# Adjacency matrix loaded by whole 1 MB tiles, and a mask ring of six halves, in a masked attention kernel

## The chip, the cores and the metric

The kernel runs on one core of a Trainium2 chip. The metric is the device time in microseconds of that core; the time before is the median of three runs.

## The reference

The inputs are `x` (6144 x 128), an adjacency matrix `adj` (6144 x 6144, int32, 0 or 1), `input` (6144 x 128) and `weight` (128 x 128). What is computed, cut to what matters:

```
anchor_adj = einsum('md,de,ne->mn', x, weight, input)      # M x N scores
scores = where(adj > 0, anchor_adj, -2**32 + 1)
out = softmax(scores / 0.07, axis=1) @ input
return layernorm(x + out)                                  # over the 128 columns
```

So every score is computed, the mask decides which of them count, and all 151 MB of `adj` have to be read.

## The kernel before

**Tiling.** The 6144 rows are cut into 12 groups of four row tiles of 128 rows. The 6144 columns are cut into three thirds of 2048 columns. A unit is one group by one third; a tile is one of the four row tiles of a unit, 128 x 2048 scores. There are 144 tiles (12 in a group), and each tile is handled as two halves of 1024 columns, called pairs in the code because a half is a pair of 512-column score blocks. So there are 288 halves, numbered m = 2n and m = 2n + 1 for tile n: the even and the odd half.

**The work of one tile.** SP (SyncE) issues all transfers. It loads the two halves of `adj` (L233, 512 KB each) into a ring of five halves. POOL (GpSimd) turns a half of int32 into a bf16 mask in two instructions: it clamps it to 0 or 1 (L287), which frees the `adj` buffer and is counted by the semaphore `clamped`, and then makes 0 or -2^100 of it (L289), counted by `mask_ready`. The masks lie in a ring of eight halves. PE (TensorE) computes the scores of a half into one of two PSUM buffers S (L411 to L413). DVE (VectorE) adds the mask, writes the scores to SBUF and takes the row maximum (L621); that frees both S and the mask, and is counted by `s_used`. DVE then sets the bias (L631), and ACT (ScalarE) does the exponential of the tile (L489).

**The second product.** The probabilities are wanted transposed and as a pair of float16 numbers, high and low. Of the four row tiles, two are transposed by PE into PSUM T (L388), and ACT and DVE make high and low of it (L502, L646). The other two go by way of `rows`: ACT writes the high part (L512), DVE the low part (L656, a 128 x 1024 instruction, counted by `row_low_ready`), and a DMA transpose issued by SP (L241) puts them into `pT`. PE then does the products with the values (L429 to L431), counted by `pv_done`.

**The order.** Every engine runs one program written out by steps t: a tile takes four steps. On DVE a half m is masked at t = 2m - 18, and the low part of the rows of tile C is written at t = 4C - 7, that is in the step after that of the odd half 2C + 5. So on DVE the order is always: L621 of the odd half, L646, L631, then L656, with some short work between. At the start of an iteration n (a tile) SP issues the load of tile n and then the transpose of tile n - 8. POOL makes the mask 2n, waits until the low rows of tile n - 6 are written, and makes the mask 2n + 1:

```
make_mask(2 * n)
wait(pool, row_low_ready, n - 5)
make_mask(2 * n + 1)
```

Some short DVE work stands at fixed places in every group: the row sums (L683 to L691), the merge (L671), the residual (L699), the statistics (L704, L705) and the fall of the maximum (L637). PE's score block of a half waits until the half two before it has been read out of S (`s_used`), L403.

Of the kernel before, what the change touches and what calls it, by code (L numbers as in the profile page):

```python
# [5 lines left out]
P = 128  # L6
# [26 lines left out]
def wait(eng, sem, value):  # L33
    if value > 0:
        eng.wait_ge(sem, value)


def build(nc, x, adj, inp, weight, out):
# [5 lines left out]
    TILES = 4  # L44
    THIRDS = 3
    CH = 512
    COLS = N // THIRDS
# [10 lines left out]
    LEAD_IN = STEPS + 4  # L58
    KB = N // CH
    K_EARLY = 4  # L60
    P_RING, ROW_RING, ADJ_RING, X_RING = 3, 3, 5, 3

# [15 lines left out]
    with ctx:  # L80
        def sb(name, shape, dt):
            return ctx.enter_context(nc.sbuf_tensor(name, shape, dt))
# [5 lines left out]
        v = [sb(f"v_{h}", [P, NB, D], f16) for h in ("high", "low")]  # L88
        qT = [sb(f"qT_{h}", [P, 2, TILES * P], f16) for h in ("high", "low")]
        scores = sb("scores", [P, 2, TILES, COLS], f32)  # L90
        adj_sb = sb("adj_sb", [P, ADJ_RING, HALF], i32)
        mask = sb("mask", [P, 2 * TILES, HALF], bf16)
        rows = sb("rows", [P, ROW_RING, max(BY_DMA), 2, CH], f16)
        pT = sb("pT", [P, P_RING, TILES, 2, BLOCKS, P], f16)
        oT = sb("oT", [P, TILES * P], f32)
# [122 lines left out]
        @block.sync  # L218
        def _(sp):
            def load_x(g):  # L220
                if g >= X_RING:
                    sp.wait_ge(out_ready, TILES * (g - X_RING + 1))
                of = x[g * TILES * P:(g + 1) * TILES * P, :].rearrange("(t p) d -> p t d", p=P)
                sp.dma_start(x_res[:, g % X_RING], of).then_inc(xres_in[g % X_RING], 16)

            def load_adj(m):
                if m >= ADJ_RING:
                    sp.wait_ge(clamped, m - ADJ_RING + 1)
                n, part = divmod(m, 2)
                U, i = divmod(n, TILES)  # L230
                g, h = divmod(U, THIRDS)
                at = h * COLS + part * HALF
                sp.dma_start(adj_sb[:, m % ADJ_RING],  # L233
                             adj[(g * TILES + i) * P:(g * TILES + i + 1) * P, at:at + HALF]).then_inc(adj_in[m % ADJ_RING], 16)

            def turn_rows(C):
                wait(sp, pv_done, BLOCKS * (C - P_RING + 1))
                D = BY_DMA[C % CHUNKS]
                sp.wait_ge(row_high_ready, C + 1)
                sp.wait_ge(row_low_ready, C + 1)  # L240
                sp.dma_start(pT[:, C % P_RING, 0:D].rearrange("p t h b q -> p (t h b) q"),  # L241
                             rows[:, C % ROW_RING, 0:D].rearrange("p t h c -> p (t h c)"),
                             transpose=True).then_inc(dma_turned[C % P_RING], 16)

            def store(g):
                sp.wait_ge(out_ready, TILES * (g + 1))
                to = out[g * TILES * P:(g + 1) * TILES * P, :].rearrange("(t p) d -> p t d", p=P)
                sp.dma_start(to, o_sb[:]).then_inc(stored, 16)

            sp.dma_start(w_sb[:], weight).then_inc(w_in, 16)  # L250
            load_x(0)
            for j in range(K_PIECES):
                part = slice(K_EDGES[j], K_EDGES[j + 1])
                sp.dma_start(v_raw[:, part], inp.rearrange("(b p) d -> p b d", p=P)[:, part]).then_inc(v_in[j], 16)
            for n in range(N_TILES):
                g, r = divmod(n, THIRDS * TILES)
                if r == 6 and g + 1 < GROUPS:
                    load_x(g + 1)
                if r == 7 and g >= 2:
                    store(g - 2)  # L260
                load_adj(2 * n)
                load_adj(2 * n + 1)
                if n >= 8:
                    turn_rows(n - 8)
            for C in range(N_TILES - 8, N_TILES):
                turn_rows(C)
            store(GROUPS - 2)
            for i in range(0, TILES, 2):
                sp.wait_ge(last_ready, i + 2)
                to = out[((GROUPS - 1) * TILES + i) * P:((GROUPS - 1) * TILES + i + 2) * P, :]  # L270
                sp.dma_start(to.rearrange("(t p) d -> p t d", p=P), o_sb[:, i:i + 2]).then_inc(stored, 16)
            sp.wait_ge(stored, 16 * (GROUPS + 1))

        @block.gpsimd
        def _(pool):
            steps = Steps(pool, pool_step)
            nc.gpsimd.memset(ident[:], 0.0).then_inc(zeroed, 1)
            pool.wait_ge(zeroed, 1)
            nc.gpsimd.affine_select(out=ident[:], in_=ident[:], compare_op=ALU.not_equal, fill=1.0, base=0,
                                    pattern=[[-1, P]], channel_multiplier=1).then_inc(ident_ready, 1)  # L280
            steps.done(nc.gpsimd.memset(half[:], -0.5))

            def make_mask(m):
                pool.wait_ge(adj_in[m % ADJ_RING], 16 * (m // ADJ_RING + 1))
                wait(pool, s_used, m - 2 * TILES + 1)
                half_mask = mask[:, m % (2 * TILES)]
                nc.gpsimd.tensor_scalar(half_mask, adj_sb[:, m % ADJ_RING], 1.0, 0.0, ALU.min, ALU.max).then_inc(clamped, 1)  # L287
                pool.wait_ge(clamped, m + 1)
                nc.gpsimd.tensor_scalar(half_mask, half_mask, BIG, -BIG, ALU.mult, ALU.add).then_inc(mask_ready, 1)  # L289

            def even_rows(g):
                pool.wait_ge(xres_in[g % X_RING], 16 * (g // X_RING + 1))
                pool.wait_ge(x_rec_ready, g + 1)
                if g:
                    pool.wait_ge(turned, turn_of["x", g - 1] + 1)
                for i in range(TILES):
                    last = nc.gpsimd.tensor_scalar(x_even[:, i], x_res[:, g % X_RING, i], x_rec[:, i:i + 1], 1.0,
                                                   ALU.mult, ALU.mult)
                last.then_inc(x_even_ready, 1)

            def normalize(g):
                pool.wait_ge(stats_ready, TILES * (g + 1))
                wait(pool, stored, 16 * g)
                steps.done(nc.gpsimd.tensor_scalar(rstd[:], meanvar[:, :, 1], 1.0, EPS, ALU.mult, ALU.add))
                steps.done(nc.gpsimd.tensor_tensor(rstd[:], rstd[:], half[:], ALU.pow))
                for i in range(TILES):
                    nc.gpsimd.tensor_scalar(o_sb[:, i], x_res[:, g % X_RING, i], meanvar[:, i, 0:1], rstd[:, i:i + 1],
                                            ALU.subtract, ALU.mult).then_inc(out_ready, 1)

            def root_variance(g):  # L310
                pool.wait_ge(stats_ready, TILES * (g + 1))
                steps.done(nc.gpsimd.tensor_scalar(rstd[:], meanvar[:, :, 1], 1.0, EPS, ALU.mult, ALU.add))
                nc.gpsimd.tensor_tensor(rstd[:], rstd[:], half[:], ALU.pow).then_inc(rstd_ready, 1)

            even_rows(0)
            for n in range(N_TILES):
                g, r = divmod(n, THIRDS * TILES)
                if r == 8 and g + 1 < GROUPS:
                    even_rows(g + 1)
                if r == 2 and g >= 2:  # L320
                    normalize(g - 2)
                if n == 1:
                    pool.wait_ge(v_low, K_EARLY)
# [3 lines that stand above are left out]
            normalize(GROUPS - 2)  # L327
            root_variance(GROUPS - 1)
# [224 lines left out]
        def _(dve):  # L553
# [54 lines left out]
            def add_mask(pair):  # L608
                n, part = divmod(pair, 2)
                U, i = divmod(n, TILES)  # L610
                h = U % THIRDS
                dve.wait_ge(s_ready, pair + 1)
                dve.wait_ge(mask_ready, pair + 1)
                if part == 0:
                    before = peak[:, h - 1, i:i + 1] if h else -3e38
                else:
                    dve.wait_ge(s_used, pair)
                    before = half_peak[:, i:i + 1]
                after = half_peak[:, i:i + 1] if part == 0 else peak[:, h, i:i + 1]
                cols = slice(part * 2 * CH, (part + 1) * 2 * CH)  # L620
                nc.vector.tensor_tensor_reduce(out=scores[:, U % 2, i, cols], in0=S[pair % 2][:], in1=mask[:, pair % (2 * TILES)],  # L621
                                               scale=1.0, scalar=before, op0=ALU.add, op1=ALU.max,
                                               accum_out=after).then_inc(s_used, 1)

# [183 lines left out]
```

## Time and profile before

| | us |
|---|---|
| time, median of three runs (lowest, highest) | 966.86 (966.46, 967.79) |
| the profiled execution: its own time | 966.53 |
| its span, first to last instruction | 964.7 |
| outside the span, 966.53 - 964.7 | 1.8 |
| PE busy in the span | 924.5 |
| DVE busy | 875.0 |
| POOL busy | 709.8 |
| ACT busy | 650.5 |
| DMA moved | 237.03 MB, mean 246 GB/s |

Times are read from one profiled execution. A busy engine is one whose instructions are being executed; instructions of SP that only wait or issue transfers are not counted. Where a row names a releaser, it is who ended an idle time of the engine.

### The profile page before, as it was taken

The page shows a single profiled execution, that of the slowest core. Times are in us where ns is not written, and L with a number is a line of the kernel's source. Part 1 is how long each engine was busy: PE and PEld are TensorE (multiplying, and loading weights), DVE is VectorE, ACT ScalarE, POOL GpSimd, SP SyncE. Part 2 cuts the span into 40 slices and gives each one's busy share as a digit, 9 for nine tenths or more (in the row PEclk, how much of TensorE's full clock was granted, in tenths as well). Part 3 has the DMA queues.
Part 4 walks back from the last instruction along what each step waited for, and adds up shares of the span by engine and source line. Part 5 has one row for each costly group of instructions (what it writes and reads, how often), then busy time and mean ns, then how long its engine had stood idle before and what let it go on. Part 6 is the DMA issues. An engine that isn't in the chain of part 4 may idle for free.

```text
span 964.7 us, 15722 instructions
## 1 busy us (share of the span) xinstructions
PE 924.5 (96%) x4926; PEld 508.1 (53%) x4926; DVE 875.0 (91%) x1641; ACT 650.5 (67%) x827; POOL 709.8 (74%) x699
## 2 busy tenths in 40 slices
PE   2789999999999999999999999999999999999995
PEld 1345555555555555555555555555555555555553
DVE  6898899899899899999999999989989989989985
ACT  2676766667666776766776766777666766667772
POOL 2998676976877877877787787687697687787620
PEclk9989999999999999999999999999999999999998
DMA  9699999999999999999999999999999999999953
GB/s 296 195 231 252 264 264 265 237 251 260 237 257 269 242 272 251 253 260 269 258 257 258 259 271 247 253 258 271 268 238 252 268 246 273 264 239 260 201 95 66
DMA packets 360131, 237.03 MB, mean 246 GB/s; under 512 B 304624, under 2 KB 323184, under 8 KB 360048
## 3 DMA queue, kind: packets, MB, share of 16 engines
q1 hardware_dynamic: 360048, 236.03, 101.3%
q8 instruction: 39, 0.64, 0.3%
q14 instruction: 44, 0.36, 0.1%
HBM read 157.35 MB, written 3.15 MB: 166 GB/s over the span
## 4 chain that ended last, share of the span: by engine, by line
PE 77%; DVE 13%; issue 7%; ACT 2%; DMA 0%; DVEq 0%; POOL 0%; POOLq 0%; ACTq 0%; SPq 0%
PE O L429 11%; PE O L431 11%; PE O L430 11%; PE S L411 10%; PE S L413 10%; PE S L412 10%; PE T L388 10%; DVE scores L621 5%; DVE rows L656 3%; DVE acc L671 1%; PE T L395 1%; PE T L369 1%; ACT scores L489 1%; DVE v_low L595 1%; DVE x_res L699 1%
## 5 line engine op out<-in xcount | busy, mean ns | idle before, releaser
L287 POOL TENSOR_SCALAR mask<-adj_sb 128x1024 bf16<-128x1024 int32 x288 | 327.9, 1139 | 179.5 <-DVE rows L656 152.5
L489 ACT ACTIVATE scores<-scores,nbias,e_row 128x2048 f32<-128x2048 f32 x144 | 301.6, 2094 | 149.9 <-DVE nbias L631 149.9
L289 POOL TENSOR_SCALAR mask<-mask 128x1024 bf16<-128x1024 bf16 x288 | 314.5, 1092 | 23.9
L646 DVE SCALAR_TENSOR_TENSOR pT<-T,pT 128x512 f16<-128x512 f32 x288 | 197.6, 686 | 52.5 <-ACT pT L502 47.1
L411 PE MATMUL S<-kT,qT_high 128*128 128x512 f16 x576 | 220.4, 383 | 1.9 <-DVE half_peak L621 1.8
L412 PE MATMUL S<-kT,qT_high 128*128 128x512 f16 x576 | 220.1, 382 | 0.0
L413 PE MATMUL S<-kT,qT_low 128*128 128x512 f16 x576 | 219.8, 382 | 0.0
L429 PE MATMUL O<-pT,v_high 128*128 128x512 f16 x576 | 218.3, 379 | 0.9 <-DVE pT L646 0.6
L431 PE MATMUL O<-pT,v_low 128*128 128x512 f16 x576 | 218.3, 379 | 0.0
L430 PE MATMUL O<-pT,v_high 128*128 128x512 f16 x576 | 218.3, 379 | 0.0
L502 ACT ACTIVATE pT<-T 128x512 f16<-128x512 f32 x288 | 168.3, 584 | 58.9 <-PE T L388 58.9
L656 DVE SCALAR_TENSOR_TENSOR rows<-scores,rows 128x1024 f16<-128x1024 f32 x144 | 186.0, 1292 | 0.0
L621 DVE CUSTOM_DVE_ANT_0 scores<-S,mask,half_peak 128x1024 f32<-128x1024 f32 x144 | 183.7, 1275 | 0.6 <-PE S L413 0.6
L388 PEld LDWEIGHTS T<-ident,scores 128*128 128x128 f32 x1152 | 144.1, 141 | 56.6 <-issue 1.3
L388 PE MATMUL T<-ident,scores 128*128 128x128 f32 x1152 | 173.3, 273 | 0.2 <-ACT scores L489 0.2
L512 ACT ACTIVATE rows<-scores 128x1024 f16<-128x1024 f32 x144 | 150.6, 1046 | 0.0
L621 DVE CUSTOM_DVE_ANT_0 scores<-S,mask,peak 128x1024 f32<-128x1024 f32 x96 | 122.4, 1275 | 0.4 <-PE S L413 0.4
L413 PEld LDWEIGHTS S<-kT,qT_low 128*128 128x128 f16 x576 | 56.7, 99 | 69.1 <-issue 2.0
L429 PEld LDWEIGHTS O<-pT,v_high 128*128 128x128 f16 x576 | 56.4, 98 | 68.1 <-DVE pT L646 0.8
L431 PEld LDWEIGHTS O<-pT,v_low 128*128 128x128 f16 x576 | 56.4, 98 | 68.0
L430 PEld LDWEIGHTS O<-pT,v_high 128*128 128x128 f16 x576 | 56.4, 98 | 66.9
L411 PEld LDWEIGHTS S<-kT,qT_high 128*128 128x128 f16 x576 | 56.7, 99 | 41.7 <-DVE half_peak L621 6.1
(77 smaller groups left out, 587.9 us busy)
## 6 DMA issues: line engine op xcount, KB each, us to landing
adj_sb<-in_adj_dram SPq DMA_DIRECT2D x288, 512.0 KB, 5.0
x_res<-in_x_dram SPq DMA_DIRECT2D x12, 256.0 KB, 3.4
out_dram<-o_sb SPq DMA_DIRECT2D x11, 256.0 KB, 3.3
scores<-in_L_gnn_input_dram SPq DMA_DIRECT2D x3, 768.0 KB, 7.6
pT<-rows SPq DMA_TRANSPOSE x144, 6.9
scores<-in_L_gnn_input_dram SPq DMA_DIRECT2D x1, 512.0 KB, 8.2
scores<-in_L_gnn_input_dram SPq DMA_DIRECT2D x1, 256.0 KB, 6.5
out_dram<-o_sb SPq DMA_DIRECT2D x2, 128.0 KB, 1.8
```

The source lines that it names most:

```text
L287: nc.gpsimd.tensor_scalar(half_mask, adj_sb[:, m % ADJ_RING], 1.0, 0.0, ALU.min, ALU.max).then_inc(clamped, 1)
L289: nc.gpsimd.tensor_scalar(half_mask, half_mask, BIG, -BIG, ALU.mult, ALU.add).then_inc(mask_ready, 1)
L388: last = nc.tensor.transpose(b[:, at:at + P], scores[:, U % 2, D + i, of:of + P], ident[:])
L411: nc.tensor.matmul(b, qT[0][:, g % 2, rows], kT[:, 0, cols], start=True, stop=False)
L412: nc.tensor.matmul(b, qT[0][:, g % 2, rows], kT[:, 1, cols], start=False, stop=False)
L413: last = nc.tensor.matmul(b, qT[1][:, g % 2, rows], kT[:, 0, cols], start=False, stop=True)
L429: nc.tensor.matmul(O[:], v[0][:, n], high, start=(j == 0), stop=False)
L430: nc.tensor.matmul(O[:], v[0][:, n], low, start=False, stop=False)
L431: nc.tensor.matmul(O[:], v[1][:, n], high, start=False, stop=(j == STEPS - 1)).then_inc(pv_done, 1)
L489: nc.scalar.activation(p, p, ACT.Exp, bias=nbias[:, U % 2, i:i + 1], scale=e_row[:, U // THIRDS % 2, i:i + 1], accum_out=sums[:, U % 3, i: ...
L621: nc.vector.tensor_tensor_reduce(out=scores[:, U % 2, i, cols], in0=S[pair % 2][:], in1=mask[:, pair % (2 * TILES)], scale=1.0, scalar=bef ...
L656: nc.vector.scalar_tensor_tensor(out=rows[:, C % ROW_RING, 0:D, 1], in0=scores[:, U % 2, 0:D, j * CH:(j + 1) * CH], scalar=PROB_SHIFT, in1 ...
```

## The change

`adj` is loaded tile by tile: one transfer of 128 x 2048 int32 (1 MB, 8 KB in each partition) instead of two of 128 x 1024, into a ring of three whole tiles (24 KB a partition) instead of five halves (20 KB). The ring of masks goes from eight halves (16 KB a partition) to six (12 KB). The thresholds follow: the load of tile n waits until both halves of tile n - 3 are clamped; the mask m waits for `s_used` of half m - 6 instead of m - 8. The wait of the odd mask for the low rows of tile n - 6 is not touched.

```diff
@@ -58,7 +58,7 @@
     LEAD_IN = STEPS + 4
     KB = N // CH
     K_EARLY = 4
-    P_RING, ROW_RING, ADJ_RING, X_RING = 3, 3, 5, 3
+    P_RING, ROW_RING, ADJ_RING, MASK_RING, X_RING = 3, 3, 3, 6, 3
 
 
 
@@ -88,8 +88,8 @@
         v = [sb(f"v_{h}", [P, NB, D], f16) for h in ("high", "low")]
         qT = [sb(f"qT_{h}", [P, 2, TILES * P], f16) for h in ("high", "low")]
         scores = sb("scores", [P, 2, TILES, COLS], f32)
-        adj_sb = sb("adj_sb", [P, ADJ_RING, HALF], i32)
-        mask = sb("mask", [P, 2 * TILES, HALF], bf16)
+        adj_sb = sb("adj_sb", [P, ADJ_RING, COLS], i32)
+        mask = sb("mask", [P, MASK_RING, HALF], bf16)
         rows = sb("rows", [P, ROW_RING, max(BY_DMA), 2, CH], f16)
         pT = sb("pT", [P, P_RING, TILES, 2, BLOCKS, P], f16)
         oT = sb("oT", [P, TILES * P], f32)
@@ -223,15 +223,14 @@
                 of = x[g * TILES * P:(g + 1) * TILES * P, :].rearrange("(t p) d -> p t d", p=P)
                 sp.dma_start(x_res[:, g % X_RING], of).then_inc(xres_in[g % X_RING], 16)
 
-            def load_adj(m):
-                if m >= ADJ_RING:
-                    sp.wait_ge(clamped, m - ADJ_RING + 1)
-                n, part = divmod(m, 2)
+            def load_adj(n):
+                if n >= ADJ_RING:
+                    sp.wait_ge(clamped, 2 * (n - ADJ_RING + 1))
                 U, i = divmod(n, TILES)
                 g, h = divmod(U, THIRDS)
-                at = h * COLS + part * HALF
-                sp.dma_start(adj_sb[:, m % ADJ_RING],
-                             adj[(g * TILES + i) * P:(g * TILES + i + 1) * P, at:at + HALF]).then_inc(adj_in[m % ADJ_RING], 16)
+                sp.dma_start(adj_sb[:, n % ADJ_RING],
+                             adj[(g * TILES + i) * P:(g * TILES + i + 1) * P, h * COLS:(h + 1) * COLS]
+                             ).then_inc(adj_in[n % ADJ_RING], 16)
 
             def turn_rows(C):
                 wait(sp, pv_done, BLOCKS * (C - P_RING + 1))
@@ -258,8 +257,7 @@
                     load_x(g + 1)
                 if r == 7 and g >= 2:
                     store(g - 2)
-                load_adj(2 * n)
-                load_adj(2 * n + 1)
+                load_adj(n)
                 if n >= 8:
                     turn_rows(n - 8)
             for C in range(N_TILES - 8, N_TILES):
@@ -281,10 +279,12 @@
             steps.done(nc.gpsimd.memset(half[:], -0.5))
 
             def make_mask(m):
-                pool.wait_ge(adj_in[m % ADJ_RING], 16 * (m // ADJ_RING + 1))
-                wait(pool, s_used, m - 2 * TILES + 1)
-                half_mask = mask[:, m % (2 * TILES)]
-                nc.gpsimd.tensor_scalar(half_mask, adj_sb[:, m % ADJ_RING], 1.0, 0.0, ALU.min, ALU.max).then_inc(clamped, 1)
+                n, part = divmod(m, 2)
+                if part == 0:
+                    pool.wait_ge(adj_in[n % ADJ_RING], 16 * (n // ADJ_RING + 1))
+                wait(pool, s_used, m - MASK_RING + 1)
+                half_mask = mask[:, m % MASK_RING]
+                nc.gpsimd.tensor_scalar(half_mask, adj_sb[:, n % ADJ_RING, part * HALF:(part + 1) * HALF], 1.0, 0.0, ALU.min, ALU.max).then_inc(clamped, 1)
                 pool.wait_ge(clamped, m + 1)
                 nc.gpsimd.tensor_scalar(half_mask, half_mask, BIG, -BIG, ALU.mult, ALU.add).then_inc(mask_ready, 1)
 
@@ -618,7 +618,7 @@
                     before = half_peak[:, i:i + 1]
                 after = half_peak[:, i:i + 1] if part == 0 else peak[:, h, i:i + 1]
                 cols = slice(part * 2 * CH, (part + 1) * 2 * CH)
-                nc.vector.tensor_tensor_reduce(out=scores[:, U % 2, i, cols], in0=S[pair % 2][:], in1=mask[:, pair % (2 * TILES)],
+                nc.vector.tensor_tensor_reduce(out=scores[:, U % 2, i, cols], in0=S[pair % 2][:], in1=mask[:, pair % MASK_RING],
                                                scale=1.0, scalar=before, op0=ALU.add, op1=ALU.max,
                                                accum_out=after).then_inc(s_used, 1)
 
```

On POOL the instructions are the same, and their waits differ. These are rows from the middle of the program of the kernel before; `adj_in` is the semaphore of an `adj` buffer's load, `row_low_ready` that of L656.

```order
502 L287 TENSOR_SCALAR mask<-adj_sb 128x1024 [waits s_used,adj_in0]
503 L289 TENSOR_SCALAR mask<-mask 128x1024 [waits clamped]
504 L287 TENSOR_SCALAR mask<-adj_sb 128x1024 [waits s_used,adj_in1,row_low_ready]
505 L289 TENSOR_SCALAR mask<-mask 128x1024 [waits clamped]
506 L287 TENSOR_SCALAR mask<-adj_sb 128x1024 [waits s_used,adj_in2]
```

And these of the changed kernel at the same place:

```order
502 L287 TENSOR_SCALAR mask<-adj_sb 128x1024 [waits s_used,adj_in2]
503 L289 TENSOR_SCALAR mask<-mask 128x1024 [waits clamped]
504 L287 TENSOR_SCALAR mask<-adj_sb 128x1024 [waits s_used,row_low_ready]
505 L289 TENSOR_SCALAR mask<-mask 128x1024 [waits clamped]
506 L287 TENSOR_SCALAR mask<-adj_sb 128x1024 [waits s_used,adj_in0]
```

No instruction moved; the odd mask no longer waits for a load of its own, and behind the name `s_used` stands the count of a half two later in DVE's order.

On SP, a stretch of the kernel before, where the loads of a tile and the transposes of the tile eight before it take turns:

```order
100 L233 DMA adj_sb<-in_adj_dram 128x1024 [waits clamped] x2
101 L241 DMA_TRANSPOSE pT<-rows 128x16x128 [waits row_low_ready,row_high_ready,pv_done]
102 L233 DMA adj_sb<-in_adj_dram 128x1024 [waits clamped] x2
103 L241 DMA_TRANSPOSE pT<-rows 128x16x128 [waits row_low_ready,row_high_ready,pv_done]
104 L233 DMA adj_sb<-in_adj_dram 128x1024 [waits clamped] x2
```

The changed kernel there:

```order
100 L231 DMA adj_sb<-in_adj_dram 128x2048 [waits clamped]
101 L240 DMA_TRANSPOSE pT<-rows 128x16x128 [waits row_low_ready,row_high_ready,pv_done]
102 L231 DMA adj_sb<-in_adj_dram 128x2048 [waits clamped]
103 L240 DMA_TRANSPOSE pT<-rows 128x16x128 [waits row_low_ready,row_high_ready,pv_done]
104 L231 DMA adj_sb<-in_adj_dram 128x2048 [waits clamped]
```

Two issues became one, and the place of the transposes among the loads is the same.

## Rows read from the trace of the kernel before

**Rows 1.** Busy time in two stretches: us, then each engine (instructions), clock, DMA.

```profile
60.00:945.00 885.00, 882.03 (x4707) 484.90 (x4705) 818.22 (x1528) 617.52 (x788) 669.17 (x655) 1.00 1.05 250
...
391.00:468.00 77.00, 76.80 (x412) 42.22 (x411) 71.48 (x137) 53.81 (x70) 60.24 (x60) 1.00 1.10 259
```

**Rows 2.** Waits from 60 to 945 us: total, times, longest.

```profile
POOL mask L287 <- DVE rows L656: 152.5, 91, 3.2
...
DVE pT L646 <- ACT pT L502: 46.9, 70, 1.5
...
PEld S L411 <- DVE half_peak L621: 6.1, 19, 0.4
```

**Rows 3.** Three DVE lines, all executions: duration ns min/median/max.

```profile
L656 DVE SCALAR_TENSOR_TENSOR rows<-scores,rows x144: 1208/1215/2066, 43.5 to 943.7; 128x1024 f16<-128x1024 f32 x144
...
L595 DVE SCALAR_TENSOR_TENSOR v_low<-scores,k_scale,v_high x12: 737/1234/1573, 19.9 to 67.1; 128x512 f16<-128x512 f32 x12
...
L699 DVE SCALAR_TENSOR_TENSOR x_res<-acc,rtotal,x_res x48: 319/343/350, 148.8 to 958.8; 128x128 f32<-128x128 f32 x48
```

**Rows 4.** Order of time, POOL then DVE, at 489 us.

```profile
488.76 1.04 POOL L287 TENSOR_SCALAR mask<-adj_sb 128x1024 bf16<-128x1024 int32 x1
489.88 1.90 POOL L289 TENSOR_SCALAR mask<-mask 128x1024 bf16<-128x1024 bf16 x1
...
489.01 1.86 DVE L656 SCALAR_TENSOR_TENSOR rows<-scores,rows 128x1024 f16<-128x1024 f32 x1
```

**Rows 5.** Order of time, POOL then DVE, at 424 to 428 us.

```profile
427.77 1.04 POOL L287 TENSOR_SCALAR mask<-adj_sb 128x1024 bf16<-128x1024 int32 x1 [1.42 <-DVE rows L656]
...
424.54 1.28 DVE L621 CUSTOM_DVE_ANT_0 scores<-S,mask,half_peak 128x1024 f32<-128x1024 f32 x1
...
426.47 1.22 DVE L656 SCALAR_TENSOR_TENSOR rows<-scores,rows 128x1024 f16<-128x1024 f32 x1
```

**Rows 6.** DVE in order of time, 441 to 468 us.

```profile
441.67 0.69 DVE L646 SCALAR_TENSOR_TENSOR pT<-T,pT 128x512 f16<-128x512 f32 x1 [1.02 <-ACT pT L502]
...
449.87 1.27 DVE L621 CUSTOM_DVE_ANT_0 scores<-S,mask,half_peak 128x1024 f32<-128x1024 f32 x1
...
451.80 0.60 DVE L699 SCALAR_TENSOR_TENSOR x_res<-acc,rtotal,x_res 128x128 f32<-128x128 f32 x2
452.32 1.22 DVE L656 SCALAR_TENSOR_TENSOR rows<-scores,rows 128x1024 f16<-128x1024 f32 x1
453.46 1.27 DVE L621 CUSTOM_DVE_ANT_0 scores<-S,mask,peak 128x1024 f32<-128x1024 f32 x1
...
456.12 1.28 DVE L621 CUSTOM_DVE_ANT_0 scores<-S,mask,half_peak 128x1024 f32<-128x1024 f32 x1
...
458.77 1.22 DVE L656 SCALAR_TENSOR_TENSOR rows<-scores,rows 128x1024 f16<-128x1024 f32 x1
459.91 1.28 DVE L621 CUSTOM_DVE_ANT_0 scores<-S,mask,peak 128x1024 f32<-128x1024 f32 x1
...
462.58 1.28 DVE L621 CUSTOM_DVE_ANT_0 scores<-S,mask,half_peak 128x1024 f32<-128x1024 f32 x1
...
464.51 1.22 DVE L656 SCALAR_TENSOR_TENSOR rows<-scores,rows 128x1024 f16<-128x1024 f32 x1
...
467.33 0.69 DVE L646 SCALAR_TENSOR_TENSOR pT<-T,pT 128x512 f16<-128x512 f32 x1 [0.40 <-ACT pT L502]
```

**Rows 7.** PE's first score matmul of two halves, in order of time.

```profile
454.80 0.39 PE L411 MATMUL S<-kT,qT_high 128*128 128x512 f16 x1 [0.20 <-DVE half_peak L621]
...
461.51 0.38 PE L411 MATMUL S<-kT,qT_high 128*128 128x512 f16 x1
```

**Rows 8.** SP's issues in order of time, and transfers' landing.

```profile
425.38 4.66 SPq L241 DMA_TRANSPOSE pT<-rows  x1
430.08 1.05 SPq L233 DMA_DIRECT2D adj_sb<-in_adj_dram  x2
...
DMA to landing us min/median/max: 4.2/6.9/9.2
```

## The prediction

> **What bounds the kernel now.** I read the busy time by stage first. From 60 to 945 us PE is busy 882.0 of 885 us at the full clock of 2.4 GHz, granted 1.00 [rows 1]; the reader is to see that PE paces the whole middle, so nothing can be won there, and whatever stops PE is lost for good. DVE comes next with 818.2 of 885 us: 66.8 us of idle time, or 5.8 us in each of the 11.5 groups of that stretch; in one group by itself, 77 us long, it is 77 - 71.48 = 5.5 us [rows 1]. POOL and ACT have slack of 200 us and more. The DMA engines' packets fill the stretch too (share 1.05), which is why transfers have to be asked about.
>
> Second, the waits [rows 2]. PE waits for nobody except for 6.1 us, in 19 small pieces, for the DVE instruction that frees S. POOL waits 152.5 us for L656, in 91 places. So POOL's rhythm is given by the low rows: it starts its masks when L656 has just ended. Third, the order of time shows the two engines beside each other [rows 4, 5, 6]. There I looked for what the changed wait of POOL moves, and for what DVE pays when the two meet.
>
> **What a meeting costs.** L656 takes 1.215 us in the median, and up to 2.066 [rows 3]. At 489.01 it started while a clamp of POOL that began at 488.76 had 0.79 us to go, and took 1.86 us: 0.65 more, that is the rest of POOL's instruction less 0.14. POOL's next instruction, at 489.88, then took 1.90 instead of 1.04: it was held until L656 ended at 490.87 [rows 4]. So the one that starts second stands still. Before the change this is rare, for most masks start behind L656: at 427.77 the clamp begins 0.08 us after L656's end at 427.69 [rows 5].
>
> The page "SBUF — State Buffer" of the Trainium skill (Who interferes with whom) states the same rule more widely: a VectorE instruction with two SBUF inputs and a GpSimd instruction that reads SBUF share a read port, and whichever starts first holds it for the whole instruction. By this rule L699 (`acc` and `x_res`, both in SBUF) meets POOL too, which its rows of before do not show (319 to 350 ns in all 48) [rows 3]; which of the two holds is weighed below by both ends of the sum.
>
> **The change, part by part.**
>
> *Loads.* The bytes are the same. SP issues one transfer for a tile instead of two, 1.05 us of issuing becomes about half; a transpose follows at once, and its issue ends at 430.04 just before the next load at 430.08 [rows 8]. SP is thus full, but PE waits for no transfer [rows 2], so I count 0. Were a larger transfer to empty the queue faster, that would be 0 as well, as PE is at 882 of 885.
>
> *The load's wait.* The load of tile n waits for the clamp of half 2n - 5. With the new rule, the clamp of half 131 can start 0.08 us after L621 of half 125 ends (424.54 + 1.28 = 425.82), and ends at 426.94; the load that needs it, of tile 68, was issued at 430.08 [rows 5, 8]. There are 3.1 us to spare, so 0; the bound is in the rivals, for POOL is later behind its short work.
>
> *The mask ring.* A mask is made six halves ahead instead of eight. DVE takes a half in about 3.2 us (885 us by 276 halves in the stretch), so six are 19 us ahead and a mask needs 2.2: no DVE wait for a mask, 0.
>
> *When POOL starts.* This is the term that counts. The odd mask 2n + 1 waited for L656 of tile n - 6; the ring of eight (half 2n - 7) was free by then. Now it also waits for L621 of the half 2n - 5. In DVE's order this comes after that L656, and it is the odd L621 that stands directly ahead of the next L656. So POOL's clamp starts 0.08 us after the odd L621's end and runs from 0.08 to 1.12 us after it, and L289 from 1.20 to 2.24. L656 starts within this time. I work it out in the stretch where DVE has no idle time, from 442 to 467 us: only the row at either end shows some [rows 6].
>
> - First tile: L621 ends at 449.87 + 1.27 = 451.14; POOL runs 451.22 to 452.26 and 452.34 to 453.38. L656 starts at 452.32, ahead of the second by 0.02: nothing. If L699 at 451.80 is held too (0.46 left, less 0.14: 0.32), L656 comes at 452.64, meets the second instruction with 0.74 left and is held 0.60: together 0.92.
> - Second: L621 ends at 457.40; POOL's second instruction runs 458.60 to 459.64; L656 at 458.77 has 0.87 ahead of it: 0.73.
> - Third: L621 ends at 463.86; the clamp runs 463.94 to 464.98; L656 at 464.51: 0.47 less 0.14, 0.33.
>
> That is 1.06 us without L699 and 1.98 with it. What of it reaches PE? PE's matmul at 454.80 waits for L621 of 453.46, which ended at 454.73: 0.07 to spare. The one at 461.51 waits for that of 459.91, ended at 461.19: 0.32 [rows 6, 7]. Without L699: 1.06 less 0.32, 0.7 us. With L699: 0.92 - 0.07 = 0.85 at the first; then 0.07 + 0.73 - 0.32 = 0.48; then 0.32 + 0.33, of which perhaps 0.3 is lost and the idle 0.40 at 467.33 takes the rest: 1.6 us. So the stretch costs 0.7 to 1.6 us a group. It recurs with the residual of each group while the next is worked on, 11 times: 8 to 18 us.
>
> In the other nine tiles of a group the distance from L621 to L656 is as short in some (425.82 to 426.47, 0.65, which costs 0.33 [rows 5]) and long in others, and idle time stands between. If half of them pay on average 0.55 us, that is 2.5 us a group, below the 5.5 of idle; between 0 and all of it reaches PE, 0 to 29 us over the program. I take 0.4 us a group here, near the low end, because the idle pieces of 0.4 to 1.0 us lie between single tiles; and 1.4 for the stretch without idle, since L699 has the same two kinds of input as L656. Sum: 1.8 x 11 = 20 us. Against the profiled execution's 966.53 this makes 986.5; the median of the runs is 0.3 above it, so 987.
>
> *The start.* Up to 60 us PE is not full, and DVE's L595 takes 737 to 1573 ns there [rows 3]; POOL will pause more, since its ring is full sooner. Twelve of them by the 0.5 us from median to least are 6 us at most to win, and the same mechanism can cost as much. I take 0, with 4 either way.
>
> **The rivals.** Within 0.2% (1.9 us) a measurement of this kernel tells nothing from no change.
>
> 1. *POOL meets L656, and PE waits for DVE*: 987, from 974 (8 us, less the start's gain) to 1014 (18 + 29). Chance 0.76.
> 2. *DVE's idle time hides it* (the other side, not slower): all meetings add some 4.5 us a group, and DVE idles 5.5. For this the price would have to be so small that the delays of the three tiles stay under 0.32 us together, a third of what rows 4 show for one; against it speaks that this stretch has no idle. Time 967, chance 0.14.
> 3. *The transposes come late*: SP is full [rows 8], so a load that waits longer pushes the transpose behind it, and PE would wait for `pT`. For it speaks a landing of up to 9.2 us after the issue; against it the 3.1 us to spare and that PE never waited for a transfer. It decides once POOL is over 3.1 us late, behind its four instructions of L307. At 1 us a group: 12 us and 979, without the first mechanism. Chance 0.06.
> 4. *The start gains and the rest is hidden*: 963, chance 0.04. The page "DMA: Bandwidth & Descriptors" of the Trainium skill (Measured) advises transfers of 1 MiB and more; it would make the loads cheaper, which here ends in the same number, as PE waits for none.
>
> **How the numbers follow.** Slower 0.76 + 0.06 = 0.82, same 0.14, faster 0.04. The likeliest alone spans 974 to 1014. Its part from 974 to 1004 (all of the dense stretch and two thirds of the 29) holds about 0.70, the third rival adds 0.05, and so the range has to reach down to the second: 966 to 1004.
>
> **What would show it.** In the changed kernel POOL's waits for L656 are mostly gone and those for L621 stand in their place. L656's median leaves 1.215 and its sum grows from some 180 us (144 x 1.215 = 175, and the few meetings) to some 220, with many of 1.5 to 2.0; L289 shows 1.9 where it was held. L699 over 400 ns would settle its part. DVE's busy time goes from 875 to above 910 us, and PE waits for L621 some 20 us in all instead of 6. I am wrong if L656's sum does not grow (then POOL does not start where I say), or if it grows and PE still stays above 99% (then the idle time hides it), or if PE waits for the transposes.

## The result, and the profile after

The changed kernel takes 1006.76 us in the median of four runs (1006.49 to 1007.83), against 966.96 for the kernel before on the same chip: a ratio of 1.0413, 95% interval 1.0397 to 1.0428. It is 40 us slower. The forecast was 987, its range ended at 1004. The sign and the mechanism came as forecast, the size is twice the forecast one.

The profiled execution took 1006.55 us, with a span of 1004.8. Busy time of its engines, from the page, and then of the stretch from 60 to 985 us, the counterpart of the first of [rows 1], 40 us longer:

```profile
PE 933.1 (93%) x4926; PEld 502.9 (50%) x4926; DVE 938.1 (93%) x1641; ACT 651.6 (65%) x827; POOL 760.6 (76%) x699
```

```profile
60.00:985.00 925.00, 891.80 (x4705) 480.41 (x4704) 879.23 (x1528) 617.80 (x788) 719.71 (x656) 1.00 0.99 239
```

With the same number of instructions, DVE's busy time in the stretch rose from 818.2 to 879.2 us: 61 us more. Its idle time fell from 66.8 to 45.8: 21 us. The difference, 40 us, is what the kernel lost. So of each microsecond that DVE's instructions grew, idle time took a third, and two thirds reached the end. PE was idle for 33.2 us (925 - 891.80) instead of 3.0; the clock stayed at its full level of 2.4 GHz, granted 1.00.

The waits of that stretch answer to [rows 2]:

```profile
POOL mask L287 <- DVE half_peak L621: 121.0, 93, 2.8
...
PEld S L411 <- DVE half_peak L621: 48.8, 73, 1.6
DVE pT L646 <- ACT pT L502: 30.9, 43, 1.5
POOL mask L287 <- DVE peak L621: 30.7, 58, 1.0
PE S L411 <- DVE half_peak L621: 28.7, 41, 1.4
...
PE O L429 <- DMA pT<-rows: 0.2, 1, 0.2
```

POOL's 152.5 us of waiting for L656 are gone; 151.7 us for L621 stand in their place. PE waits for L621: its weight loads for 48.8 us instead of 6.1, its matmuls themselves for 28.7. For a transfer PE waited 0.2 us.

Which DVE instructions grew? Groups by line (us, mean ns, idle before), and the durations of three lines, as in [rows 3]:

```profile
L656 DVE SCALAR_TENSOR_TENSOR rows<-scores,rows 128x1024 f16<-128x1024 f32 x144 | 210.7, 1463 | 0.0
...
L699 DVE SCALAR_TENSOR_TENSOR x_res<-acc,rtotal,x_res 128x128 f32<-128x128 f32 x48 | 36.4, 796 | 0.1
L680 DVE COPY total<-sums 128x4 f32<-128x4 f32 x12 | 10.4, 866 | 0.0
L584 DVE TENSOR_SCALAR x_rec<-x_pow 128x4 int32<-128x4 int32 x12 | 9.3, 774 | 0.4
```

```profile
L656 DVE SCALAR_TENSOR_TENSOR rows<-scores,rows x144: 1209/1227/2079, 42.7 to 983.8; 128x1024 f16<-128x1024 f32 x144
...
L699 DVE SCALAR_TENSOR_TENSOR x_res<-acc,rtotal,x_res x48: 318/692/1202, 149.4 to 998.8; 128x128 f32<-128x128 f32 x48
...
L595 DVE SCALAR_TENSOR_TENSOR v_low<-scores,k_scale,v_high x12: 736/1440/1589, 20.9 to 67.4; 128x512 f16<-128x512 f32 x12
```

The kernel before had these four groups at

```profile
L656 DVE SCALAR_TENSOR_TENSOR rows<-scores,rows 128x1024 f16<-128x1024 f32 x144 | 186.0, 1292 | 0.0
...
L699 DVE SCALAR_TENSOR_TENSOR x_res<-acc,rtotal,x_res 128x128 f32<-128x128 f32 x48 | 14.5, 341 | 0.1
L680 DVE COPY total<-sums 128x4 f32<-128x4 f32 x12 | 4.2, 346 | 0.0
L584 DVE TENSOR_SCALAR x_rec<-x_pow 128x4 int32<-128x4 int32 x12 | 2.0, 170 | 0.4
```

That is +24.7, +21.9, +6.2 and +7.3 us: 60.1 of the 63.1 that DVE's busy time grew in the whole span. L656, on which the forecast looked, is less than half of it. L699, with an eighth of its elements and about a quarter of its duration (0.34 us against 1.21), costs nearly as much. And two instructions of 128 x 4 elements grow from 0.17 and 0.35 us to 0.77 and 0.87 in the mean.

The stretch of [rows 6], in the changed kernel: POOL, then DVE, in order of time.

```profile
467.06 1.04 POOL L287 TENSOR_SCALAR mask<-adj_sb 128x1024 bf16<-128x1024 int32 x1 [0.67 <-DVE peak L621]
468.18 1.05 POOL L289 TENSOR_SCALAR mask<-mask 128x1024 bf16<-128x1024 bf16 x1
...
474.53 1.04 POOL L287 TENSOR_SCALAR mask<-adj_sb 128x1024 bf16<-128x1024 int32 x1 [0.50 <-DVE peak L621]
475.65 1.10 POOL L289 TENSOR_SCALAR mask<-mask 128x1024 bf16<-128x1024 bf16 x1
...
482.06 1.04 POOL L287 TENSOR_SCALAR mask<-adj_sb 128x1024 bf16<-128x1024 int32 x1 [0.50 <-DVE peak L621]
483.18 1.90 POOL L289 TENSOR_SCALAR mask<-mask 128x1024 bf16<-128x1024 bf16 x1
```

```profile
465.62 1.27 DVE L621 CUSTOM_DVE_ANT_0 scores<-S,mask,half_peak 128x1024 f32<-128x1024 f32 x1
...
467.55 1.82 DVE L699 SCALAR_TENSOR_TENSOR x_res<-acc,rtotal,x_res 128x128 f32<-128x128 f32 x2
469.29 1.21 DVE L656 SCALAR_TENSOR_TENSOR rows<-scores,rows 128x1024 f16<-128x1024 f32 x1
...
475.13 0.45 DVE L637 SCALAR_TENSOR_TENSOR fall<-nbias 128x4 f32<-128x4 f32 x1
475.51 1.38 DVE L699 SCALAR_TENSOR_TENSOR x_res<-acc,rtotal,x_res 128x128 f32<-128x128 f32 x2
476.81 1.21 DVE L656 SCALAR_TENSOR_TENSOR rows<-scores,rows 128x1024 f16<-128x1024 f32 x1
...
482.54 1.63 DVE L656 SCALAR_TENSOR_TENSOR rows<-scores,rows 128x1024 f16<-128x1024 f32 x1
```

POOL's clamp starts 0.17 us after the odd L621 (the row at 465.62) has ended (467.06 against 465.62 + 1.27 = 466.89), where the forecast had 0.08. Then the meetings: the pair of L699, 0.60 us before, takes 1.82. It is two instructions; the first stood until the clamp ended, and the second met L289, which had begun in between. L656 behind them starts when POOL is done, at 469.29, and takes its plain 1.21. In the second tile L637 and L699 pay and again L656 does not; in the third there is no short work, and L656 pays 0.41 (1.63).

What PE made of it, in its first score matmuls of three halves; in the kernel before they started at 454.80 and 461.51 [rows 7] and, in the row shown last, at 467.35:

```profile
471.76 0.39 PE L411 MATMUL S<-kT,qT_high 128*128 128x512 f16 x1 [1.41 <-DVE half_peak L621]
...
479.29 0.39 PE L411 MATMUL S<-kT,qT_high 128*128 128x512 f16 x1 [0.65 <-DVE half_peak L621]
...
485.43 0.39 PE L411 MATMUL S<-kT,qT_high 128*128 128x512 f16 x1
```

```profile
467.35 0.38 PE L411 MATMUL S<-kT,qT_high 128*128 128x512 f16 x1
```

The lag behind the kernel before is 16.96, 17.78 and 18.08 us. Three halves ahead of the first of them it was 15.55 (460.75 against 445.20). So the dense stretch costs 2.5 us a group; a whole group loses 3.6 (40 us by 11), and the other 1.1 us come in the tiles just ahead of the stretch, by the same comparison. It comes out alike all along: in the nine groups from the third to the eleventh the lag grows by 3.7 us each, by 4.0 in one of them.

### The profile page after: what moved, and what is told of

Read it like the earlier page. It is cut to its first block, busy times and chain, and to the rows that moved or that the text cites. A ratio compares the mean times of both kernels' runs of the same rounds, so it can differ in the third digit from the quotient of the medians.

```text
span 1004.8 us, 15577 instructions
## 1 busy us (share of the span) xinstructions
PE 933.1 (93%) x4926; PEld 502.9 (50%) x4926; DVE 938.1 (93%) x1641; ACT 651.6 (65%) x827; POOL 760.6 (76%) x699
## 3 DMA queue, kind: packets, MB, share of 16 engines
q1 hardware_dynamic: 339312, 236.02, 95.9%
## 4 chain that ended last, share of the span: by engine, by line
DVE 37%; PE 35%; issue 21%; ACT 2%; POOL 2%; DMA 2%; DVEq 0%; POOLq 0%; ACTq 0%; SPq 0%
DVE scores L621 13%; DVE rows L656 6%; PE O L429 5%; PE O L431 5%; PE O L430 5%; PE S L411 5%; PE S L413 4%; PE S L412 4%; PE T L388 4%; DVE x_res L699 3%; DVE pT L646 2%; DVE acc L671 2%; DMA pT<-rows 2%; DVE nbias L631 2%; DVE total L683 1%
## 5 line engine op out<-in xcount | busy, mean ns | idle before, releaser
L287 POOL TENSOR_SCALAR mask<-adj_sb 128x1024 bf16<-128x1024 int32 x288 | 311.0, 1080 | 173.6 <-DVE half_peak L621 121.0
L289 POOL TENSOR_SCALAR mask<-mask 128x1024 bf16<-128x1024 bf16 x288 | 373.3, 1296 | 23.8
L411 PE MATMUL S<-kT,qT_high 128*128 128x512 f16 x576 | 220.2, 382 | 31.6 <-DVE half_peak L621 28.7
L656 DVE SCALAR_TENSOR_TENSOR rows<-scores,rows 128x1024 f16<-128x1024 f32 x144 | 210.7, 1463 | 0.0
L621 DVE CUSTOM_DVE_ANT_0 scores<-S,mask,half_peak 128x1024 f32<-128x1024 f32 x144 | 183.5, 1274 | 0.0
L621 DVE CUSTOM_DVE_ANT_0 scores<-S,mask,peak 128x1024 f32<-128x1024 f32 x96 | 122.1, 1272 | 0.0
L411 PEld LDWEIGHTS S<-kT,qT_high 128*128 128x128 f16 x576 | 56.4, 98 | 85.2 <-DVE half_peak L621 48.8
```

The lines of the kernel that those rows point to most:

```text
L287: nc.gpsimd.tensor_scalar(half_mask, adj_sb[:, n % ADJ_RING, part * HALF:(part + 1) * HALF], 1.0, 0.0, ALU.min, ALU.max).then_inc(clamped, 1)
L411: nc.tensor.matmul(b, qT[0][:, g % 2, rows], kT[:, 0, cols], start=True, stop=False)
L656: nc.vector.scalar_tensor_tensor(out=rows[:, C % ROW_RING, 0:D, 1], in0=scores[:, U % 2, 0:D, j * CH:(j + 1) * CH], scalar=PROB_SHIFT, in1 ...
```

## The experiments

Theory A is the forecast's mechanism: the ring of six ties the start of the odd clamp to the odd L621, POOL then runs into L656 and the short DVE work ahead of it, DVE gets late and PE waits for S. Theory B is that the loads of 1 MB delay the transposes or the masks. Theory C is that six masks are too few as such, whatever POOL waits for. An expectation names a line by the kernel that it speaks of; rows of an experiment carry that kernel's own line numbers.

**The mask ring alone.** The kernel before, with its loads of 512 KB, and six masks:

```diff
-        mask = sb("mask", [P, 2 * TILES, HALF], bf16)
+        mask = sb("mask", [P, 6, HALF], bf16)
...
-                wait(pool, s_used, m - 2 * TILES + 1)
+                wait(pool, s_used, m - 6 + 1)
```

> The kernel before with one change: the ring of masks is six halves instead of eight; adj is loaded by halves into its ring of five, as before. Theory A (the mask ring sets when POOL starts, and POOL and DVE's instructions with two SBUF inputs hold each other up): all of the loss is here, 1000 to 1010 us, DVE busy about 935 us. Theory B (the loss comes with the 1 MB loads and their wait on the clamps, by late transposes): 965 to 970 us.

1010.34 us, ratio 1.0447 (1.0431 to 1.0463). That is just above the expected range. The loss is there without any 1 MB load, and DVE is busy 937.7 us, as in the changed kernel. So B is refuted as far as it blames the 1 MB loads. But this kernel is not the changed one with other loads: its interval lies above that of the changed kernel (1.0397 to 1.0428), and here PE does wait for transposes.

```profile
PEld O L429 <- issue: 27.6, 32, 2.1
...
PE O L429 <- DMA pT<-rows: 11.0, 13, 1.7
```

In the changed kernel PE waits 2.0 and 0.2 us there. PE waits for L621 less than there: 33.6 and 22.6 us, at its weight loads and its matmuls, against 48.8 and 28.7. So six masks with the ring of five halves bring late transposes on top of the meetings, and the ring of three whole tiles does not. No run separates how the loss divides here; the next experiment has no such waits.

**Eight masks, without the wait for the rows.** This takes away only what held the odd clamp until L656 was over; no datum hangs on that wait.

```diff
                 make_mask(2 * n)
-                wait(pool, row_low_ready, n - 5)
                 make_mask(2 * n + 1)
```

> The kernel before (eight masks, adj by halves) without POOL's wait for the low rows ahead of the odd mask; that wait guards no data. Theory A: the odd mask is then released by the odd L621 eight halves back, which on DVE also stands right ahead of an L656, so POOL meets L656 and L699 as in the changed kernel: 995 to 1010 us with the large ring. Theory B, and a third theory, that six masks are simply too few: 965 to 970 us, as the masks come no later than before.

1003.73 us, 1.0376 (1.036 to 1.0391). With all eight masks and the old loads nine tenths of the loss are there (36 of 40 us), and PE waits for no transfer. L656 and the wait of POOL in this kernel, whose lines from there on stand one lower:

```profile
L655 DVE SCALAR_TENSOR_TENSOR rows<-scores,rows 128x1024 f16<-128x1024 f32 x144 | 209.1, 1452 | 0.0
```

```profile
POOL mask L287 <- DVE half_peak L620: 106.0, 82, 2.9
```

Both are the changed kernel's picture. It is the moment at which POOL starts that costs, not the number of masks; C falls.

**Seven masks.** As the first edit, with 7 in place of 6.

> The kernel before with a ring of seven masks, adj by halves. The ring then frees the odd mask by the even L621 (half 2n - 6), one half after the L656 that it waited for, and the even mask by an odd L621 right ahead of an L656. Theory A: POOL's start is again tied to L621, the even mask's clamp begins just ahead of L656: slower than before, 985 to 1010 us. If the number of masks in advance were what counts, seven would lie between eight and six, near 980, and nothing of DVE's instructions would be longer.

1001.4 us, 1.035 (1.0333 to 1.0367). One more mask gives back 9 us of the 43 of six masks with these loads. DVE's instructions are still longer, L656 at 202.0 us and L699 at 38.0 in all, which C does not give. With seven, the mask m waits for L621 of half m - 7, so the even clamps now start behind an odd L621.

**Six masks and 1 MB loads, but POOL waits for the next L656.** One number of the changed kernel:

```diff
-                wait(pool, row_low_ready, n - 5)
+                wait(pool, row_low_ready, n - 4)
```

> The changed kernel (1 MB loads, six masks) with one number changed: ahead of the odd mask 2n + 1 POOL waits for the low rows of tile n - 5 instead of n - 6, that is for the L656 that comes right after the odd L621 which frees the ring. POOL starts later than in the changed kernel, but behind L656. Theory A: the time comes back to 964 to 972 us, DVE busy about 875 us, with the loads and the ring untouched. Theory B and the third (too few masks): no better than 1007 us, rather worse, as each clamp and each load behind it comes later.

985.32 us, 1.0185 (1.0168 to 1.0202). DVE falls from 938.1 to 883.8 us and L699 to its old 14.5; 21 us come back by this number alone. But 18 remain, more than the 964 to 972 us expected by A, and PE hardly waits for L621 any more (1.1 us at its weight loads). Something else does:

```profile
PEld O L429 <- issue: 31.6, 33, 2.3
ACT rows L512 <- DMA pT<-rows: 21.3, 24, 2.5
...
PE O L429 <- DMA pT<-rows: 15.1, 21, 2.0
```

The clamp comes later, the load of the tile three ahead waits for it, and the transpose stands behind that load in SP's queue. This is the forecast's third rival, absent from the changed kernel and real here.

**The same, and the transpose ahead of the load.**

```diff
-                load_adj(n)
                 if n >= 8:
                     turn_rows(n - 8)
+                load_adj(n)
```

> The kernel of e4_wait_next_rows (1 MB loads, six masks, POOL's odd mask behind the next L656) with SP's two steps in the other order: the transpose of tile n - 8 is issued ahead of the load of tile n, so a load that waits for its clamp no longer holds the transpose. In e4 PE waited 15 us for transposed rows and some 30 more at its weight loads. Theory A2 (what is left in e4 is the load's wait holding the transposes): 965 to 970 us and no PE wait for pT from the DMA. If the rest of e4 is DVE's meetings, which are still 9 us above those of before: 980 to 986 us.

974.3 us, 1.006 (1.0047 to 1.0072): another 11 us, and no wait of PE for a transfer is left. The time lies between the two expected ranges, so both causes had a part in what was left. So of the 40 us, 34 are recovered without giving back the ring of six or the 1 MB loads. The rest shows on DVE: 895.0 us busy, 20 more than before, and in PE's waits

```profile
PEld S L411 <- DVE half_peak L621: 15.0, 36, 0.6
```

against 6.1 in the kernel before. Of the 20 us, L656 has 13.9 (199.9) and L685, 128 x 4 elements in 24 places, 14.5:

```profile
L685 DVE SCALAR_TENSOR_TENSOR total<-total,sums 128x4 f32<-128x4 f32 x24 | 19.1, 796 | 0.8
```

while L683 fell by 12.4 (16.2 to 3.8) and others changed less. A later clamp only moves the meetings.

**The swap on SP alone,** in the changed kernel.

> The changed kernel with only SP's order exchanged (transposes ahead of loads). Theory A: 1003 to 1008 us, for there PE waits for DVE and not for the transposes. Theory B (late transposes have a large part in the 40 us): 975 to 995 us.

1006.58 us, 1.0397 (1.0383 to 1.0411), no change. The swap is worth 11 us where the transposes are late and nothing where DVE is.

**1 MB loads or halves.** The kernel of 974.3 us, with `adj` loaded by halves into a ring of five again.

> The kernel of e6_rows_first with adj loaded by halves into the ring of five, as before; six masks, POOL's odd mask behind the next L656, transposes ahead of loads. If the 1 MB loads have no part in the time: 973 to 976 us, as e6. If they save what e1 against the changed kernel points to (3.6 us): 976 to 980.

972.68 us, 1.0074 (1.0058 to 1.0091), against 1.006 (1.0047 to 1.0072) with whole tiles: the intervals overlap. With the transposes ahead of the loads, 1 MB or halves makes no difference that is seen. With the transposes behind the loads it can: six masks cost 1.0447 with halves in a ring of five and 1.0413 with whole tiles in a ring of three, and only the first showed late transposes. Whether the size of the load or that of the ring makes this was not tried apart.

**L289 over half its width.** The changed kernel; the other half of each mask stays 0 or 1.

```diff
-                nc.gpsimd.tensor_scalar(half_mask, half_mask, BIG, -BIG, ALU.mult, ALU.add).then_inc(mask_ready, 1)
+                nc.gpsimd.tensor_scalar(half_mask[:, :CH], half_mask[:, :CH], BIG, -BIG, ALU.mult, ALU.add).then_inc(mask_ready, 1)
```

> The changed kernel with L289 on 512 of the 1024 columns; the other half of each mask is left at 0 or 1, so the output is another. POOL starts as early and as late as in the changed kernel, but its second instruction is about half as long. If what costs is the time for which POOL's instruction still runs when DVE's arrives: L656 and L699 get shorter and about half of the 40 us goes, 975 to 992 us. If the loss came from POOL's later start by itself: 1000 to 1007 us.

977.71 us, 1.0119 (1.0104 to 1.0134). POOL is busy for 612.5 us instead of 760.6, so its part in a half is 0.5 us shorter. 28 of the 40 us are gone, and DVE's busy time is 895.8. L699 is at 27.0 us and L656 at 196.6, so both shrink with the length of POOL's instruction, as A says. Some of the gain belongs to the start: by the sixth tile this kernel is 6.9 us ahead of the kernel before, the changed one 0.8. From there to the end it loses 16 us, where the changed kernel loses 41.

**The residual on ACT.** L699 leaves DVE: ACT scales `acc`, and `x` is not added.

```diff
+                for i in tiles:
+                    nc.scalar.activation(x_res[:, g % X_RING, i], acc[:, i], ACT.Copy,
+                                         scale=rtotal[:, i:i + 1]).then_inc(y_ready, 1)
...
-                    if k == 9:
-                        add_residual(g, (0, 1))
-                    if k == 13:
-                        add_residual(g, (2, 3))
```

In the changed kernel:

> The changed kernel with L699 taken off DVE: ACT scales the product by the reciprocal sums, and the addition of x is left out. L699's 48 instructions took 39 us in the changed kernel against some 16 before. If L699's part reaches PE like L656's, about half of the 40 us goes: 980 to 990 us. If L656 alone makes the loss: 1000 to 1006 us. If the loss were in loads and transposes: 1004 to 1007.

991.67 us, 1.0243 (1.0227 to 1.0258), just above the expected range. DVE is busy for 909.2 us, 29 less; L656 grew to 215.4, so it takes over about 5 us of the meetings. And in the kernel before:

> The kernel before with the same edit as e9_residual_on_act (ACT scales the product, x is not added, L699 is gone from DVE). DVE does 14.5 us less, but PE paces this kernel: 966 to 968 us, so that the 15 us which the edit took from the changed kernel are those of L699 meeting POOL and not DVE's work as such. If DVE's own work were on the path before already: 955 to 963.

976.78 us, 1.011 (1.0095 to 1.0125): this missed. DVE is busy for 12 us less and the kernel is 11 us slower, and DVE's waits for ACT, which has four extra instructions in each group (16.2 us in all), have grown:

```profile
DVE pT L660 <- ACT pT L503: 73.0, 98, 1.5
```

against 46.9 in [rows 2]. So without L699 on DVE the change costs 1.0243 against 1.011, about 13 us, where it costs 40 with it. That L699 alone makes the other 27 is not shown: it takes the two edits to add up, and moving L699 also moves what stands behind it.

**The start.** Two attempts to make POOL miss L595, which the change lengthened (median 1234 to 1440 ns). Both hold masks back by waits for `v_low`, the first in the kernel of 974.3 us:

```diff
+                if 3 <= n < 10:
+                    pool.wait_ge(v_low, n + 3)
```

> The kernel of e6_rows_first, and in the start POOL makes the masks of tiles 3 to 9 only behind the L595 that follows on DVE, so that L595 is met by no clamp. The L595 instructions lie on the chain that sets the first 60 us and their sum is 5 us above twelve times the least. If that is what they cost there: 2 to 4 us less than e6_rows_first, 962 to 966 us. If the start is bound by something else, equal to e6_rows_first.

974.54 us, 1.0063 (1.005 to 1.0075), no change: the added waits were nearly always over when POOL came to them (it waited once, for 2.5 us). The second, in the kernel before, binds:

```diff
+                if m % 2 and 3 <= m <= 15:
+                    pool.wait_ge(v_low, 5 + m // 2)
```

> The kernel before (eight masks, adj by halves) with one added rule for the start: POOL makes the masks 3 and 4, 5 and 6, up to 15 in twos, each two behind an L595 of DVE, so that the next L595 meets at most the last of four instructions. In e10, whose POOL work was shorter, PE was 6.9 us earlier by the sixth tile and L595's median was 747 ns instead of 1234. If L595's meetings set the start: 2 to 5 us less than before, 962 to 965 us, L595's median below 1.1 us. If the two masks come too late for the third to sixth half, or the start is set by something else: 966 us or a little more.

981.16 us, 1.0131 (1.0114 to 1.0148): missed too. L595's median fell to 748 ns as intended, but the late clamps held the loads and the transposes behind them, and PE's weight loads stood still for 13.5 us in four pieces, the longest 7.4 us:

```profile
POOL mask L289 <- DVE v_low L597: 18.2, 4, 8.6
...
PEld O L431 <- issue: 13.5, 4, 7.4
```

No version was faster than the kernel before. Eight masks together with 1 MB loads were not tried.

## Why the prediction was wrong in size

**Which engine bounds, and who will be late: right.** DVE became late, and PE waited for L621, with the clock unchanged.

**Loads, the load's wait, the mask ring: right.** Theirs were the zeros of the sum. PE waited 0.2 us for transfers, DVE for no mask, and the swap in the changed kernel moved nothing. The zero of the load's wait holds for the ring of three tiles; six masks with the ring of five halves did show late transposes.

**When POOL starts: right in kind.** The experiment without the row wait shows it by itself. The clamp starts 0.17 us after L621 and not 0.08; that moves each meeting by 0.09.

**The price of a meeting: right for L656, wrong for L699.** In the third tile the clamp had 0.56 us to go when L656 came (483.10 - 482.54); less 0.14 that is 0.42, and measured is 0.41. But the forecast held L699 once, for 0.32 us per pair. Each of the two instructions meets POOL anew, and the pair paid 1.22. In the second tile L699 and L637 paid 1.07 us together, on which it had counted nothing, and L656, for which it had counted 0.60 and 0.73 in the first two tiles, paid nothing behind them. The page "SBUF — State Buffer" of the Trainium skill (Who interferes with whom), cited in the forecast, was borne out on the disputed point: L699 takes up to 1202 ns.

**The size of the sum is the step that failed,** in both of its terms, 1.4 + 0.4 us a group:

| a group (by 11) | forecast: DVE grows | reaches PE | measured: DVE grows | reaches PE |
|---|---|---|---|---|
| dense stretch, 3 tiles | 2.0 | 1.4 | 2.7 | 2.5 |
| other nine tiles | 2.5 | 0.4 | 2.8 | 1.1 |
| together | 4.5 | 1.8 | 5.5 | 3.6 |

How much DVE grows was forecast within a fifth, 4.5 against 5.5 (61 us by 11), but that is partly luck. For L656 the working gives 4.2 us a group (0.60, 0.73 and 0.33 in the stretch, and 2.5 elsewhere); measured are 2.2 (24.7 by 11). For L699 it gives 0.3, measured 2.0; for the instructions of 128 x 4 elements nothing, measured 1.2 for L584 and L680 alone. The errors nearly cancel.

What was off most is the share that reaches PE, 40% against 66%; with the growth of DVE it makes the factor of two. For the dense stretch I let reserves and the idle time at 467.33 take 0.6 of 2.0 us; 2.5 of 2.7 went through, as that idle time comes behind the L621 for which PE waits. For the nine others I took a value "near the low end" because idle pieces stand between the tiles. But a wait of PE happens at each half whose L621 is late by more than its own reserve, and idle time of DVE behind it gives nothing back. Just ahead of the dense stretch DVE used up the whole 1.02 us of idle time of the row at 441.67 [rows 6], and PE still fell back by 0.9 us there (its lag went from 14.65 to 15.55). For this mechanism the forecast named 1014 as its upper end; the range was cut at 1004, which was 2.8 us too low.

**The start: 0 within 4, right.** The changed kernel is 0.8 us ahead by the sixth tile.

**The rivals.** Idle time did not hide it: it took 21 of 61 us. The late transposes were absent here and cost 11 us as soon as POOL was made later still, with PE's waits as the third rival describes them. The start did not gain. Of the signs named in advance, POOL's waits, DVE above 910 us and L699 above 400 ns came; L656's sum reached 210.7, not 220, from the 186.0 of before and not from 180, and PE's waits for L621 (28.7 us, and 48.8 of its weight loads) passed the 20 us forecast.

## What to carry to other kernels

When an edit of a buffer ring changes the instruction behind which an engine starts, list everything that the partner engine runs in the next microseconds, the tiny instructions too, and count each one as a meeting of its own. Then ask how late the bounding engine's next input may be at each single place: idle time that comes after it does not repay a wait. And a wait that guards no data may be an alignment worth some per cent; before it is made idle by another, look at what it kept apart.

## What the runs showed of the hardware

- DVE instructions of 128 x 4 elements can stand for a whole POOL instruction: L584 rose from 0.17 to 0.90 us in the median, L680 from 0.38 to 0.95. L584 has a single tensor input and L680 is a copy, so it is not only instructions with two; I had not counted them. The page "SBUF — State Buffer" of the Trainium skill (Who interferes with whom) names `copy` and `tensor_scalar` among the operations that can take the port pair shared with GpSimd, when their operands meet the conditions of a faster mode; these two lines agree with it. L621, which reads one of its two inputs from PSUM, stays at 1.27 to 1.28 us beside a running L289.
- A pair of short instructions pays more than one long one. The pair of L699 (0.60 us alone) lost 1.22 us to a clamp and an L289; L656 (1.21 alone) loses at most 0.87 (2.079 - 1.21).
- The packets of the DMA engines took less time in the changed kernel for the same bytes, 95.9% against 101.3% of the span. In absolute terms, by the spans, that is 964 against 977 us. That it comes from the 8 KB in a partition is not shown: the pair that differs in the loads alone points the same way (930 us in the kernel of 974.3 us, 980 with halves), but the swap on SP by itself brought 964 down to 918 with the same loads, and the kernel without the row wait took 944 with halves. Nothing waited for it:

```profile
q1 hardware_dynamic: 339312, 236.02, 95.9%
```

```profile
q1 hardware_dynamic: 360048, 236.03, 101.3%
```

- Where PE had pauses early on, the clock fell. In the kernel with the gated start, from 60 to 120 us, PE was busy for 49 of 60 us and the mean granted clock was 0.86, between the levels of 2.4 and 1.2 GHz; in the kernel before it was 0.99 in the same stretch. In steps of 5 us: from 60 to 65 PE ran nothing, from 65 to 70 it was busy for 4.0 us at a granted clock of 0.50, that is 1.2 GHz, and from 75 to 80 it was at 1.00 again.

```profile
60.00:120.00 60.00, 49.16 (x245) 26.78 (x246) 39.79 (x62) 33.44 (x41) 42.52 (x41) 0.86 0.90 219
```
